# Nine bias places, six stack places, the second batch's first projections inside the attention, a ScalarE bias for the hidden layer

### Which function is being tuned?

```python
# a layer (L0, then L3); H = 16 heads of 8
emb = silu(sin_emb(timestep)) @ W_ada + b_ada
scale, shift = split(emb)
x = ln(src) * (1 + scale) + shift
q, k, v = x @ Wq + bq, x @ Wk + bk, x @ Wv + bv       # each to (B, 16, 512, 8)
scores = einsum("bhqd,bhkd->bhqk", q / sqrt(8), k) + attention_bias   # (2, 16, 512, 512)
scores = where(src_mask, -inf, scores)
ctx = einsum("bhqk,bhkd->bhqd", softmax(scores), v)
x = x + (ctx @ Wo + bo)
h = ln(x) * g2 + beta2
u = h @ W1 + b1                                        # (2, 512, 512)
x = x + (u * sigmoid(1.702 * u)) @ W2 + b2
# between the layers: the expert of each sequence (gelu, 128 -> 512 -> 128, layer norm),
# then a rotation of the features
```

### Which lines change?

- Nine bias places instead of six. The stacks have places for six steps instead of eight, reused in turn; a load into a place waits for the scores of the step that had it, and brings its mask row itself.
- The second batch's centring comes into the dense pieces (`DENSE`), and its input and conditioning weights are loaded later, behind seven heads of bias.
- The hidden layer's bias is no longer a bf16 product on TensorE (with the split into three rows on GpSimd); ScalarE adds it while copying the bank to `hidden`, which frees the bank, and the tanh and the product with it read `hidden`.
- The first layer's weights, the expert's and the second layer's are loaded in another order, each with a semaphore of its own; `squares` shares its buffer with `ctx_t`.
- All four order tables are new. Of TensorE's, three rows of sixteen are shown.

```diff
-BIAS_HEADS = 6
+BIAS_HEADS = 9
+STACKS = 6
...
 PE_ORDER = (
-    "......sssssssTTTTsss..ssTTTTsssTTTTs",
-    "ssssTTTTsssTTTTsssCsCsTTTsTssCTTTTs",
...
-    "sssTTTTsssFCsTTTTsssCsCTTTTsssCssTTTTFTTTTCCCCF.............",
+    "sssssssTsTsTsTsTsTsTsTsTsT",
+    "s.ssTT.ssTsTTC..C...CsssTTTTCsTsFTsTTTsss..TsT",
...
+    "sTsTCCCCsssTFsTsTTsTTsTsTsTTsTsTssTTTsTCCCCTTFTTTTTTTTTTTTTTCCCCF.............",
...
-          ("spread", norm("ada", 0)), ("q", 0), ("k", 0), ("keys", 0), ("centre", norm("ada", 1)), ("v", 0)]
-DENSE = [("variance", norm("ada", 1)), ("spread", norm("ada", 1)), ("cond", 1), ("q", 1), ("k", 1), ("v", 1),
+          ("spread", norm("ada", 0)), ("q", 0), ("k", 0), ("keys", 0), ("v", 0)]
+DENSE = [("centre", norm("ada", 1)), ("variance", norm("ada", 1)), ("spread", norm("ada", 1)), ("cond", 1), ("q", 1), ("k", 1), ("v", 1),
...
-        hid_split = sb("hid_split", [2, PARTS, F], BF16)
-        hid_bias = sb("hid_bias", [P, 2, F], BF16)
+        b1 = sb("b1", [P, 2, FC])
...
-                l, i = step // NI, step % NI
-                b = i // IB
-                h0 = (i % IB) * G
+                l, b, i = step // NI, step % NI // IB, step % STACKS
+                h0 = (step % IB) * G
                 heads = slice(i * G, (i + 1) * G)
+                if step >= STACKS:
+
+                    sp.wait_ge(scores_ready, TILES * (step - STACKS + 1))
                 src = scratch_q[b][l].rearrange("i j (d h) n -> (i j d) h n", h=H)
                 sp.dma_start(q_stack[0:KP, heads, :], src[:, h0:h0 + G, :]).then_inc(stacks_in[i], 16)
                 src = scratch_k[b][l].rearrange("j (d h) n -> (j d) h n", h=H)
                 for p in range(PARTS):
                     rows = slice(p * PARTS * HD, (p + 1) * PARTS * HD)
                     sp.dma_start(k_stack[rows, heads, :], src[:, h0:h0 + G, :]).then_inc(stacks_in[i], 16)
+                sp.dma_start(k_stack[KP:KR, heads, :],
+                             key_mask[ROW * b:ROW * b + 1, :].unsqueeze(1).to_broadcast([1, G, S])).then_inc(stacks_in[i], 16)
...
-            sp.dma_start(x[:, 1, :], a["x_t"][1]).then_inc(x_in[1], 16)
             qkv_weights(1)
-            sp.dma_start(w_ada[:, 1, :], a[f"{LAYERS[1]}_cond_W_ada"]).then_inc(ada_in[1], 16)
-            for head in range(BIAS_HEADS - 3):
+            for head in range(3):
...
             store_parts(0)
             sp.wait_ge(key_step, 1)
-            for b in range(B):
-                sp.dma_start(k_stack[KP:KR, b * H:(b + 1) * H, :],
-                             key_mask[ROW * b:ROW * b + 1, :].unsqueeze(1).to_broadcast([1, H, S])).then_inc(key_rows_in, 16)
             sp.wait_ge(parts_out, 16 * 2 * PARTS)
             load_stacks(0)
             for n in range(3):
-                first_bias(BIAS_HEADS - 3 + n)
+                first_bias(3 + n)
                 load_stacks(1 + n)
+            first_bias(6)
+            sp.dma_start(x[:, 1, :], a["x_t"][1]).then_inc(x_in[1], 16)
+            sp.dma_start(w_ada[:, 1, :], a[f"{LAYERS[1]}_cond_W_ada"]).then_inc(ada_in[1], 16)
+            for head in range(7, BIAS_HEADS):
+                first_bias(head)
             store_parts(1)
             sp.wait_ge(parts_out, 16 * 2 * PARTS * 2)
             load_block(1)
 
+            def dense_weights(l):
+                n = LAYERS[l]
+                sp.dma_start(wo[:, l, :], a[f"{n}_cond_Wo"]).then_inc(attn_w_in[l], 16)
+                sp.dma_start(w1[:, l, :], a[f"{n}_cond_W1"]).then_inc(ffn_w_in[l], 16)
+                sp.dma_start(w2[:, l, :, :], a[f"{n}_cond_W2"].rearrange("(c p) n -> p c n", p=P)).then_inc(ffn_w_in[l], 16)
+
+            dense_weights(0)
             for l, n in enumerate(LAYERS):
-                sp.dma_start(wo[:, l, :], a[f"{n}_cond_Wo"]).then_inc(attn_w_in, 16)
-                sp.dma_start(w1[:, l, :], a[f"{n}_cond_W1"]).then_inc(ffn_w_in, 16)
-                sp.dma_start(w2[:, l, :, :], a[f"{n}_cond_W2"].rearrange("(c p) n -> p c n", p=P)).then_inc(ffn_w_in, 16)
-            sp.wait_ge(hid_step, 5)
-            sp.wait_ge(fill_done, 5)
-            for l in range(2):
-                sp.dma_start(hid_bias[0:PARTS, l, :], hid_split[l:l + 1, :, :]).then_inc(hid_bias_in, 16)
+                for c in range(FC):
...
+            dense_weights(1)
+
             for k in range(B, BLOCKS):
                 store_parts(k)
                 sp.wait_ge(parts_out, 16 * 2 * PARTS * (k + 1))
-
-                sp.wait_ge(scores_ready, IB * TILES * (k - 1))
                 load_block(k)
...
                         act.wait_ge(hid_ready, n + 1)
                         if c == 0:
                             act.wait_ge(parts_out, 16 * 2 * PARTS * min(k + 2, BLOCKS))
+                            act.wait_ge(b1_in, 16 * 2 * FC)
+                        nc.scalar.activation(hidden[:, c, :], bank_of(("hid", n)), ACT.Identity, scale=1.0,
+                                             bias=b1[:, k // B, c:c + 1]).then_inc(hid_based, 1)
+                        yield
+                        act.wait_ge(hid_based, n + 1)
                         if c > 1:
                             act.wait_ge(act_ready, n - 1)
-                        nc.scalar.activation(gate[:, c % 2, :], bank_of(("hid", n)), ACT.Tanh, scale=0.851).then_inc(gate_ready, 1)
+                        nc.scalar.activation(gate[:, c % 2, :], hidden[:, c, :], ACT.Tanh, scale=0.851).then_inc(gate_ready, 1)
...
-                    pe.wait_ge(fill_done, 5)
-                    pe.wait_ge(hid_bias_in, 16 * 2)
-                    pe.wait_ge(ffn_w_in, 16 * 4)
-                nc.tensor.matmul(bank, hid_bias[:, l, c * P:(c + 1) * P], ones_bf[:, :], start=True, stop=False)
-                nc.tensor.matmul(bank, w1[:, l, c * P:(c + 1) * P], y[:, :], start=False, stop=True).then_inc(hid_ready, 1)
+                    pe.wait_ge(ffn_w_in[l], 16 * 2)
+                nc.tensor.matmul(bank, w1[:, l, c * P:(c + 1) * P], y[:, :], start=True, stop=True).then_inc(hid_ready, 1)
...
+                centre(1)
+                yield
                 variance(1)
...
-                n = head % (B * H)
+                n, place = head % (B * H), head % (STACKS * G)
                 if m % TILES == 0:
                     step = m // TILES
-                    pe.wait_ge(stacks_in[step % NI], 16 * (1 + PARTS) * (step // NI + 1))
+                    pe.wait_ge(stacks_in[step % STACKS], 16 * (2 + PARTS) * (step // STACKS + 1))
+                    if step == 0:
+                        pe.wait_ge(ones_row_in, 16)
                 if m >= BANKS:
                     pe.wait_ge(row_done, m - BANKS + 1)
                 bank = score[:, m % BANKS, :]
                 if general:
                     nc.tensor.matmul(bank, ident_bf[:, :], neg_mask[:, QT * (n // H) + t, :], start=True, stop=False)
-                nc.tensor.matmul(bank, q_stack[:, n, t::QT], k_stack[:, n, :], start=not general, stop=True).then_inc(scores_ready, 1)
...
-            centre(1)
             values(0)
             pe.wait_ge(flag_ready, 1)
             by_query = sum((pe.value_load(flag_i[ROW * b:ROW * b + 1, 0:1], min_val=0, max_val=1) for b in range(1, B)),
                            pe.value_load(flag_i[0:1, 0:1], min_val=0, max_val=1))
-            pe.wait_ge(key_rows_in, 16 * (1 + B))
...
-                        nc.vector.scalar_tensor_tensor(hidden[:, c, :], gate[:, c % 2, :], 1.0, bank_of(("hid", n)),
+                        nc.vector.scalar_tensor_tensor(hidden[:, c, :], gate[:, c % 2, :], 1.0, hidden[:, c, :],
                                                        ALU.add, ALU.mult).then_inc(act_ready, 1)
```

More of the change, by code:

```diff
@@ L67 @@
 PE_ORDER = (
-    "......sssssssTTTTsss..ssTTTTsssTTTTs",
-    "ssssTTTTsssTTTTsssCsCsTTTsTssCTTTTs",
[L70 to L82, removed]
-    "sssTTTTsssFCsTTTTsssCsCTTTTsssCssTTTTFTTTTCCCCF.............",
+    "sssssssTsTsTsTsTsTsTsTsTsT",
+    "s.ssTT.ssTsTTC..C...CsssTTTTCsTsFTsTTTsss..TsT",
+    "sTsTsTsTsTCCCsssTTsTCsssTTFssTsTTsTT",
+    "sTsTsTssTsTsTCCCsssTTsTsTCsssTTFs",
+    "sTsTTTsTsTsTsssTsTsCCsssTTsTCCss",
@@ new lines @@
+    "sTFsTsTTs.TsTs.sTsT.ssT.sTTsTsTsT.CCC.....s.s",
+    "ssT..C....FsssTTTTsss....sssT.sTsT.ssTTs.",
+    "sTsTTT.sTC.Css.sTsTsTC...CsssTTFTTTsTTsTsTsTTsTTTTCCCCTTFTT",
+    "sssTTssTsTsTTsTsTTssTTTsCCCCsssTFsT",
+    "sTsT.TsTsTs.ssTTs.sTs.sTTTs.sTsCCs.....s.",
+    "sssT.s.CsssT....CsssTFsTsTss....ss",
+    "sT.sTsT.sTsTTsTsT.TTTT.CC.Css.sTsTsTC...FsssTTTTTTTsTTTTTTTCCCCTTFTTTTT",
+    "sssTTsTsTsTsTTsTsTCCCCsssTFsTsTsTs.T",
+    "sTs.sTsT.sTss.TTsTsTsT.sCCs....s.sssT.",
+    "s.C.sssTTTCsssTFsTsTsTTTsTssTsTsTTsT",
@@ L84 @@
+    "sTsTCCCCsssTFsTsTTsTTsTsTsTTsTsTssTTTsTCCCCTTFTTTTTTTTTTTTTTCCCCF.............",
 )
 DVE_ORDER = (
[L87 to L102, removed]
+    "....................mmmmrmmmmrmmmmrmmmmr",
+    "mm.m.mrmm...........m.mr.mn..m.m.mr.m.m.mmr",
+    "mmmmrmmmmrmmmmrnmmmmr",
+    "mmmmrmmmrmmmmmrmmmnrm",
+    "mmmmrmmmmrmmmmrmmmmrn",
+    "mmmmrm.mmmr.m.mmmrm.m....m.r.m",
```

(96 more changed lines are left out.)

### What did one profiled run look like?

One profiled execution on the slowest core, in us unless ns is written; L12 is line 12 of the kernel. 1 busy time (PEld: TensorE's weight loads), 2 busy tenths in 40 slices (PEclk: granted clock), 3 DMA queues, 4 the chain that ended last, 5 costly groups with the idle time before them and its releaser, 6 DMA issues.

```text
span 400.7 us, 6706 instructions
## 1 busy us (share of the span) xinstructions
PE 355.0 (89%) x2202; PEld 209.4 (52%) x2202; DVE 288.4 (72%) x1022; ACT 229.6 (57%) x396; POOL 150.0 (37%) x156
## 2 busy tenths in 40 slices
PE   4725689999999999999889999998999999999566
PEld 2314266565656655566546446665566545556132
DVE  2551799879798687599757774999888687895132
ACT  3410265867768653956737457767677664768201
POOL 2205245545454342264434322625546333452010
PEclk9985689999999999999999999999999999999959
DMA  5889999999999840366999631788999654700000
GB/s 164 324 268 240 222 292 303 288 303 336 381 379 308 303 186 1 119 226 235 317 270 244 247 105 62 267 311 280 276 300 334 255 204 164 279 7 0 0 0 28
DMA packets 27571, 88.39 MB, mean 221 GB/s; under 512 B 5064, under 2 KB 15886, under 8 KB 19344
## 3 DMA queue, kind: packets, MB, share of 16 engines
q10 hardware_dynamic: 8936, 61.08, 44.2%
q1 hardware_dynamic: 18600, 26.86, 23.1%
HBM read 81.04 MB, written 6.82 MB: 219 GB/s over the span
## 4 chain that ended last, share of the span: by engine, by line
PE 73%; issue 12%; DVE 6%; DMA 4%; ACT 2%; POOL 1%; SPq 0%; POOLq 0%; ACTq 0%; DVEq 0%
PE ring L843 25%; PE ctx_acc L854 13%; PE score L833 13%; PE ring L745 4%; PE ring L796 3%; PE ring L715 2%; PE ring L701 2%; PE ring L695 2%; DMA k_stack<-scratch_k 2%; PE ring L807 2%; PE ring L753 2%; PE ring L708 1%; PE ring L744 1%; DMA scratch_k<-work 1%; PE ring L862 1%
## 5 line engine op out<-in xcount | busy, mean ns | idle before, releaser
L539 POOL TENSOR_TENSOR bias<-row_max,bias 128x512 f32<-128x512 f32 x128 | 132.3, 1049 | 173.9 <-DVE row_max L1153 173.3
L1153 DVE CUSTOM_DVE_ANT_0 bias<-score,bias 128x512 f32<-128x512 f32 x256 | 166.4, 685 | 20.2 <-issue 18.6
L631 ACT ACTIVATE probs<-ring 128x512 f32<-128x512 f32 x256 | 135.2, 602 | 56.9 <-PE ring L843 54.3
L843 PEld LDWEIGHTS ring<-const,bias 128*128 128x128 f32 x1024 | 114.7, 143 | 35.7 <-issue 25.7
L843 PE MATMUL ring<-const,bias 128*128 128x128 f32 x1024 | 129.2, 276 | 4.2 <-ACT bias L623 3.7
L833 PE MATMUL score<-k_stack,q_stack 73*128 73x512 bf16 x256 | 79.1, 388 | 7.9 <-DVE row_max L1153 7.0
L854 PE MATMUL ctx_acc<-probs,v 128*9 128x512 f32 x512 | 65.6, 594 | 0.0
L623 ACT ACTIVATE bias<-bias,row_max 128x512 f32<-128x512 f32 x64 | 46.0, 721 | 28.0 <-DVE row_max L1153 27.9
L833 PEld LDWEIGHTS score<-k_stack,q_stack 73*128 73x128 bf16 x256 | 28.0, 115 | 51.4 <-DVE row_max L1153 42.9
L1160 DVE TENSOR_SCALAR bias<-bias,row_max 128x512 f32<-128x512 f32 x64 | 46.1, 720 | 0.9
L496 POOL TENSOR_TENSOR rstd<-rstd,minus_half 128x4 f32<-128x4 f32 x10 | 10.3, 1028 | 48.6 <-DVE rstd L961 48.5
(11 more groups left out here) (106 smaller groups left out, 243.3 us busy)
## 6 DMA issues: line engine op xcount, KB each, us to landing
bias<-in_bias_dram ACTq DMA_DIRECT2D x58, 1024.0 KB, 7.7
bias<-in_bias_dram SPq DMA_DIRECT2D x6, 1024.0 KB, 10.1
scratch_q<-work SPq DMA_DIRECT2D x12, 384.0 KB, 3.9
q_stack<-scratch_q SPq DMA_DIRECT2D x16, 288.0 KB
k_stack<-scratch_k SPq DMA_DIRECT2D x48, 96.0 KB
scratch_k<-work SPq DMA_DIRECT2D x12, 128.0 KB, 4.1
w<-in_L_cond_W_dram SPq DMA_DIRECT2D x4, 256.0 KB, 31.5
x<-in_x_t_dram SPq DMA_DIRECT2D x2, 256.0 KB, 2.9
```

The lines of the kernel that those rows point to most:

```text
L539: nc.gpsimd.tensor_tensor(tile, top.to_broadcast([P, S]), tile, ALU.subtract).then_inc(shift_pool, 1)
L631: nc.scalar.activation(probs_of(step, j, c), bank_of(("turn", n)), ACT.Exp, scale=-1.0).then_inc(probs_ready, 1)
L843: mm = nc.tensor.transpose(bank[:, t * P:(t + 1) * P], bias[:, head % BIAS_HEADS, t, c * P:(c + 1) * P], ident)
L1153: nc.vector.tensor_tensor_reduce(bias[:, slot, t, :], score[:, m % BANKS, :], bias[:, slot, t, :], 1.0, LOWEST, ALU.add, ALU.max, row_max[ ...
```

### How long did it take before?

| | us |
|---|---|
| median of 3 runs | 406.22 |
| lowest to highest | 403.78 to 410.21 |
| the profiled execution | 402.47 |
| its span | 400.7 |
| TensorE busy | 355.0 (89%) |
| VectorE busy | 288.4 (72%) |
| ScalarE busy | 229.6 (57%) |
| GpSimd busy | 150.0 (37%) |

### What was predicted before the run?

The prediction took TensorE to bound the kernel from about 60 to 366 us. Its terms, the largest a net -6 us from the early start, summed to -12, so 406.2 becomes 394 us, 385 to 403 in 8 of 10.

### Did it help?

Run time went up by 5.3%.

The changed kernel takes 426.66 us (median, 423.96 to 429.14) beside 405.75 us: ratio 1.0531, 95% interval 1.0442 to 1.062, so slower by 4.4 to 6.2%. The profiled execution has a span of 427.4 us instead of 400.7. TensorE is busy as long as before, 354.5 against 355.0 us, and idle 27 us more: 427.4 - 354.5 = 72.9 against 400.7 - 355.0 = 45.7.

A forecast was written before the change was run, and what follows sets the result against it.

The forecast's parts named there:

- The first score comes at about 32.5 us: Start of the attention: TensorE's first score was expected at about 32.5 us instead of 43.55.
- The early start is worth 11 us, less 5 us for the second batch's work inside the attention: Kernel start: scores begin 11 us earlier, the second batch's projections cost about 5 us inside the attention; net -6 us.
- Nine bias places take about a microsecond from the waits for row maxima: Attention: nine places for bias should shorten TensorE's waits for row maxima by about a microsecond.
- The hidden layer's bias is worth 4 us: Hidden layer: 16 bias products leave TensorE, -4 us in all; ScalarE's 16 passes of 0.6 us are off the path.
- Fewer scores ahead of context products, -4, and single turns, +1.6: TensorE's table: scores ahead of context products go from 48 to 4, -4 us; 53 more single turns ahead of scores, +1.6.
- Nine more turns at the end, paced by exponentials, +1.5: After the last score: about nine more turns, exponentials at 0.6 us against turns at 0.45, +1.5 us.
- The strongest way to the other side: Up to 120 us: bias loads, not TensorE, set the pace; new stalls add some 10 us, 411 us; slower had chance 0.07.

### Why was the prediction wrong?

The forecast was 394 us (385 to 403) with 0.66 for faster and 0.07 for slower; measured were 426.7 us. The main cause of the slowdown is that TensorE, which takes its work in the order of a table, waited for transfers that the change had put behind or among bias loads: 19.6 us for the second batch's input, whose load now stands behind seven bias heads of 1 MB, and 5.8 and 8.4 us for the stacks of the second layer's two blocks (q and k, which go through DRAM), which now travel beside a burst of bias loads; 33.8 us together. With the input's load put back to its early place the kernel took 415.5 us, ratio 1.020 to the kernel before instead of 1.053, and the 19.6 us were gone from the trace. With the bias loads around the two hand-overs cut to a quarter as well it took 392.3 us, ratio 0.963, and the waits for the two blocks' stacks were zero, but that kernel leaves 7.5 MB out. With every byte moved, the input early and the bias loads of both hand-overs held back until the first stack had landed, it took 405.2 us, ratio 0.987: a little faster than the kernel before, and not by the 12 us of the forecast. The prediction's sum had no term for when the transfers land that the moved work and the later scores need.

- *The first score comes at about 32.5 us.* It came at 32.18 us.
- *The early start is worth 11 us, less 5 us for the second batch's work inside the attention.* This step failed. It priced that work, the projections moved into the attention, by TensorE's time alone and never asked when its input lands, although the diff shows the load moved behind seven bias heads. TensorE reached it at 46.7 us; the input, issued at 40.33, landed at 66.2. The start won 11.4 us and the wait took 19.6. The clock fell too: 0.60 granted during it and 0.82 from 66 to 80 us, and 1.00 from 47 to 66 us with the load back in its place. The gain was sized too well besides: it counted on full clock for the moved work, but the scores and turns that took its place then ran at the lower clock, 1.28 us a pair from 37.85 us on instead of 0.66 later, at a granted clock of 0.53 from 30 to 41 us.
- *Nine bias places take about a microsecond from the waits for row maxima.* These waits fell by more, from 7.0 to 3.6 us, with new tables beside the new places. The price was put at nothing, and this step failed too. Places let scores run ahead of turns, and each bias place is reloaded after four turns. Ahead of both blocks of the second layer the new table has turns in long rows (`TTTTTTTsTTTTTTT` ahead of the fourth), 0.44 us each, so that 1 MB is asked for every 1.8 us. That is an estimate of 580 GB/s, where the engines moved 333 GB/s in the mean from 300 to 320 us. The transfers that the next scores need come into that burst. At the fourth block the last store took 13.3 us instead of about 7 in the kernel before, with four bias loads in 6.3 us beside it; at the third the first stack took 12.2 us to land instead of 7.2. That the burst is the cause was tested in two ways. With less bias moved the waits of 14.5 us vanished. With four loads of each burst held until the first stack had landed, and nothing left out, they fell to 1.3 us; 7 us came back as waits for row maxima. How much of those 7 us is the amount of bytes and how much the hold, which left the engines at 163 to 221 GB/s in between, stays open. Whether six places with these tables, or nine with the old ones, would do the same was not tried. The page before hinted at it: of the slices that the prediction took to be nine tenths busy or more, three are at 8, and the two from 190 to 210 us, ahead of the third block's scores, have the DMA engines at 9.
- *The hidden layer's bias is worth 4 us.* The trace gives about 2 (353.2 us of TensorE's work instead of 355.0 with that change alone); the times of that run, 400.5 to 415.5 us, scatter too much to say. The sum took ScalarE's extra passes to be off the path, and inside the attention they are on it: the hidden layer and the products behind it took 7.94 us instead of 7.73 in the first block, as each quarter now waits for two passes of ScalarE and one of VectorE. Only the last block, at the end, became shorter, 9.1 us instead of 10.8. Of the 16 bias products, said to be half at the lower clock, three took the 0.58 to 0.63 us of that clock.
- *Fewer scores ahead of context products, -4, and single turns, +1.6.* A single turn ahead of a score takes the same 0.44 us as in a row, so the second term was nothing. Its 53 counts every turn ahead of a score (66 before, 119 after); of single ones there are 73 more. The first term was not measured by itself. TensorE's work in the run without these stalls is 345.5 us, 9.5 below the kernel before. About 2 of them are the bias; how the rest is shared between this term and the projections at full clock is not shown.
- *Nine more turns at the end, paced by exponentials, +1.5.* The turns were not paced so: 14 in a row took 6.35 us, 0.45 each. From the last score to the end it is 43.2 us (384.18 to 427.4) instead of 36.7, but it is 43.2 also in the run that took 392.3 us, so it looks more like moved work than like a loss.
- *The strongest way to the other side: bias loads set the pace to 120 us and the time is 411.* It had the right resource, full DMA engines, and the wrong form. Supply on the whole was not the limit at the start: with the input early, TensorE did 18.3 us of work in the 19 us that had been empty, with the engines as full. What failed there was the place of one transfer of 256 KB in the queue.

The Trainium skill, in "DMA: Bandwidth & Descriptors", section "Queues, rings and completion order", says that on each DMA engine the descriptors are consumed in the order of the ring. By that, a small load behind bias loads waits for what is ahead of it, and the trace agrees: 25.9 us for 256 KB at 40.33 us, 2.6 us for the same size at the start. The same section says that an engine takes turns between the queues that have work; so SyncE's stores have no precedence over ScalarE's bias loads, and the trace agrees, with a store of 13.3 us beside four such loads.

### What carries over to other kernels?

When work is moved from in front of a loop into it, price the landing of its inputs at their new place in the queue beside the moment when the in-order engine reaches it; one small transfer behind several large ones can stop all engines, here for 19.6 us. A prefetch (here of the bias) that runs further ahead can make larger bursts: look at what transfer that others wait for, here a trip through DRAM, falls into them, and try to hold the prefetch back before you cut the depth. A pass added on another engine is off the path only if the chain through it has slack. A table that reads well in engine time says nothing of all this; windows with the engines at zero and the DMA share near one do.

### What did the runs show of the hardware?

- A 256 KB load took 2.6 us into idle engines and 25.9 us behind queued bias loads, at 240 to 307 GB/s moved meanwhile.
- Loads of 1 MB beside a trip through DRAM: a 128 KB store took 13.3 us with four of them issued within 6.3 us, and 3.5 us with those loads cut to a quarter.
- The stretch from 47 to 66 us, in which TensorE stood idle, had a granted clock of 0.60, and the 14 us after it 0.82; with TensorE at work in the same stretch it was 1.00. TensorE's busy time was 354.5 us in the changed kernel (mean clock 0.911), 349.8 with the input early (0.929) and 345.5 with neither stall (0.950), for the same 2186 products, so a stall here cost more than its length.
- After TensorE's first long wait a turn of four fp32 transposes and a score took 1.28 us at a granted clock of 0.53, and 0.66 us at 1.00.
